# A recommendation tower: an eleventh table looked up by matmul, its first table in four pieces, and three units moved between the outputs of layer 2

## The diff under test

Table 5 joins table 4 in the last group, so eleven tables are looked up and fifteen gathered, the last unit of a tile has three, and the units hold other tables. The first table comes in four pieces on two queues, and its high and low halves are multiplied by halves, with the ids of later tables spread between them. The ids are spread by matmuls over 125 rows (ten or eleven with ids, the rest zeros) instead of ten, behind four matmuls on zeros; three matmuls on zeros before the first lookup and five before the dot products of tile 1 are gone. The memset of xT's padding moves from VectorE's start to behind group 1. Units 11, 14 and 15 are transposed between the two outputs of layer 2, and layer 3 of tile 1 goes behind the dot products of tile 3.

```diff
-HOT_GROUPS = [[1], [0, 9], [12, 16], [17, 19], [22, 25], [4]]
+HOT_GROUPS = [[1], [0, 9], [12, 16], [17, 19], [22, 25], [4, 5]]
-UNITS = [[2, 3, 5, 6], [7, 8, 10, 11], [13, 14, 15, 18], [20, 21, 23, 24]]
+UNITS = [[2, 3, 6, 7], [8, 10, 11, 13], [14, 15, 18, 20], [21, 23, 24]]
-DENSE_SLOT = 27
+DENSE_SLOT = 19
+    PIECES = [(0, 2), (2, 5), (5, 8), (8, 10)]
...
-        pick = sb("pick", [NT, NT], fp32r)
+        pick = sb("pick", [RP, NT], fp32r)
+        ids_r = lo[0][:, PC[0]:PC[0] + B // D, :].rearrange("p c d -> p (c d)")
...
sync:
             load_first(sp, 1)
+            load_first(sp, 3)
...
tensor:
-            def look_up_first():
+            def look_up_first(part, half):
                 n = PC[0]
+                for c in range(half * n // 2, half * n // 2 + n // 2):
+                    if part is hi:
+                        pe.wait_ge(one_hot_ready, c + 1)
+                        pe.wait_ge(hi_ready, [i for i, (a, e) in enumerate(PIECES) if a <= c][-1] + 1)
+                    elif c == half * n // 2:
+                        pe.wait_ge(lo_ready, half + 1)
...
-            pe.wait_ge(ident_ready, 1)
-            spread_ids(0, AT_ONCE)
-            stay_warm(ps_big[:, 0, :].rearrange("p (a b) -> p a b", b=P), 3)
-            look_up_first()
-            spread_ids(AT_ONCE, NT)
+            stay_warm(ps_big[:, 0, :].rearrange("p (a b) -> p a b", b=P), 4)
+            spread_ids(0, 5)
+            look_up_first(hi, 0)
+            look_up_first(lo, 0)
+            spread_ids(5, 8)
+            look_up_first(hi, 1)
+            spread_ids(8, NT)
+            look_up_first(lo, 1)
+            pe.wait_ge(ident_ready, 1)
             transpose_dense()
...
             transpose_unit(8)
-            stay_warm(ps_t[1], 5)
             dot_products(1)
             layer1(0)
             transpose_unit(9)
             transpose_unit(10)
-            layer2(0)
+            layer2(0, [0])
             transpose_unit(11)
+            layer2(0, [1])
             dot_products(2)
...
-            layer2(1)
+            layer2(1, [0])
             transpose_unit(14)
+            transpose_unit(15)
+            layer2(1, [1])
+            dot_products(3)
             layer3(1)
-            transpose_unit(15)
-            dot_products(3)
             layer1(2)
...
vector:
-            nc.vector.memset(xT[:, :, SLOTS:], 0.0).then_inc(xT_padded, 1)
+            for t in range(TILES):
+                last = copy(ids_r[:, bass.ts(t, P)], still[0:RP, :])
...
             for c in range(PC[0]):
-                if c in (7, 8):
-                    take_lo(0, 0, c - 7)
+                if c in (4, 8):
+                    take_lo(0, 0, c // 8)
                 build(0, c)
...                                             # behind group 1's one-hots:
+            nc.vector.memset(xT[:, :, SLOTS:], 0.0).then_inc(xT_padded, 1)
...
+            take_over(2, 1)
             take_unit(13)
-            take_over(2, 1)
+            take_unit(15)
             relu2(1)
...
scalar:
             load_first(act, 0)
-            move_ids(0, 4)
-            round_hi(0)
-            move_ids(4, 5)
+            load_first(act, 2)
+            move_ids(0, 1)
+            round_first(0)
+            round_first(1)
+            move_ids(1, 3)
+            round_first(2)
+            round_first(3)
+            move_ids(3, 5)
             round_hi(1)
...
+            take_over(2, 3)
             take_unit(12)
-            take_over(2, 3)
+            take_unit(14)
             relu2(1)
-            take_unit(14)
```

More of the change, by code:

```diff
@@ L85, in dlrm_tower @@
     LAST = NG - 1
+    PIECES = [(0, 2), (2, 5), (5, 8), (8, 10)]
+    assert PC[0] == PIECES[-1][1]
     HALF = B // 2
@@ L133, in dlrm_tower @@
         row_no = sb("row_no", [P, sum(KINDS)])
-        ids_int = sb("ids_int", [NT, B], int32)
-        ids_r = sb("ids_r", [NT, B], fp32r)
-        pick = sb("pick", [NT, NT], fp32r)
+        ids_int = denseT.rearrange("p t b -> p (t b)")[0:NT, :].bitcast(int32)
+        pick = sb("pick", [RP, NT], fp32r)
         ids_b = sb("ids_b", [RP, NT, B], mybir.dt.int16)
@@ L149, in flat @@
             return bank.rearrange("p a b -> p (a b)")
-        ps_ids = [flat(ps_m[0]), flat(ps_m[1]), flat(ps_t[0]), flat(ps_t[1]), ps_big[:, 1, :], ps_big[:, 2, :],
+        ps_ids = [flat(ps_m[0]), flat(ps_m[1]), flat(ps_t[0]), ps_big[:, 1, :], flat(ps_t[1]), ps_big[:, 2, :],
                   ps_big[:, 3, :]]
@@ L182, in dlrm_tower @@
         ids_in = sem("ids_in")
+        ids_padded = sem("ids_padded")
         ids_rounded = sem("ids_rounded")
@@ L189, in dlrm_tower @@
         dense_moved = sem("dense_moved")
-        first_in = [sem(f"first_in{h}") for h in range(2)]
+        first_in = [sem(f"first_in{h}") for h in range(len(PIECES))]
         table_in = [sem(f"table_in{j}") for j in range(NT)]
@@ L230, in move_unit @@
             t, k = divmod(s, NU)
-            dst = xT[:, bass.ts(t, P), UNIT_SLOTS[k]:UNIT_SLOTS[k] + 4]
-            return copy(dst, ps_t[s % 2].rearrange("p v b -> p b v"))
+            n = len(UNITS[k])
+            dst = xT[:, bass.ts(t, P), UNIT_SLOTS[k]:UNIT_SLOTS[k] + n]
+            return copy(dst, ps_t[s % 2][:, 0:n, :].rearrange("p v b -> p b v"))
         def gram_columns(j, columns, c_rows):
@@ L258, in load_tables, with load_first, hi_done @@
                     queue.dma_start(raw[p][a:e, i], rows[a:e]).then_inc(table_in[j], 16)
-        def load_first(queue, half):
-            n = PC[0] // 2
+        def load_first(queue, piece):
+            first, end = PIECES[piece]
             rows = tables[HOT_GROUPS[0][0]].rearrange("(p c) d -> p c d", c=PC[0])
             for a, e in ((0, SPLIT), (SPLIT, RP)):
-                queue.dma_start(raw[0][a:e, 0, half * n:half * n + n], rows[a:e, half * n:half * n + n]
-                                ).then_inc(first_in[half], 16)
+                queue.dma_start(raw[0][a:e, 0, first:end], rows[a:e, first:end]).then_inc(first_in[piece], 16)
+        def hi_done(j, half):
+            return 2 * j + half + 1 + (len(PIECES) - 2) if j > 0 else (2, 4)[half]
         block = ctx.enter_context(nc.Block())
@@ L320, in spread_ids @@
                     wait(pe, ids_moved, j - AT_ONCE + 1)
-                    nc.tensor.matmul(ps_ids[j % AT_ONCE][0:RP, :], pick[:, j:j + 1].to_broadcast([NT, RP]), ids_r[:, :],
+                    nc.tensor.matmul(ps_ids[j % AT_ONCE][0:RP, :], pick[:, j:j + 1].to_broadcast([RP, RP]), ids_r[:, :],
                                      start=True, stop=True).then_inc(ids_spread, 1)
-            def look_up_first():
+            def look_up_first(part, half):
                 n = PC[0]
[L326 to L337, removed]
+                for c in range(half * n // 2, half * n // 2 + n // 2):
[4 more added lines that the diff above has]
+                        pe.wait_ge(lo_ready, half + 1)
+                    last = nc.tensor.matmul(ps_big[:, 0, :], part_of(part, 0, 0, c), one_hot[:, c // 2, c % 2, :],
+                                            start=(part is hi and c == 0), stop=(part is lo and c == n - 1))
+                    if part is lo and c % 2 == 1 and c < n - 1:
+                        last.then_inc(one_hot_used, 1)
+                if part is lo and half == 1:
+                    last.then_inc(group_sums, 1)
             def look_up(p):
@@ L345, in look_up @@
                     if c == 0:
-                        pe.wait_ge(hi_ready, 2 * TABLES_TO[p])
+                        pe.wait_ge(hi_ready, hi_done(TABLES_TO[p] - 1, 1))
                         pe.wait_ge(lo_ready, 2 * TABLES_TO[p])
@@ L360, in look_up_half @@
                     pe.wait_ge(group_moved, LAST - 1)
-                    pe.wait_ge(hi_ready, 2 * NT)
+                    pe.wait_ge(hi_ready, hi_done(NT - 1, 1))
                     pe.wait_ge(lo_ready, 2 * NT)
@@ L378, in transpose_dense @@
                 pe.wait_ge(dense_in, 16)
-                pe.wait_ge(ids_moved, 4)
+                pe.wait_ge(ids_moved, 5)
                 for t in range(TILES):
@@ L446, in layer1, with layer2 @@
                     last.then_inc(h1_sums[o], 1)
-            def layer2(t):
+            def layer2(t, outputs=range(OC2)):
                 if t == 0:
                     pe.wait_ge(w2_in, 32)
-                for o in range(OC2):
+                for o in outputs:
                     for c in range(OC1):
@@ L473, in stay_warm @@
             def stay_warm(where, n):
-                if where is ps_t[1]:
-                    pe.wait_ge(xT_act, moved_by_act(NU * 2))
                 for i in range(n):
                     nc.tensor.matmul(where[:, i % 2, :], still[:], still[:], start=True, stop=True)
-            pe.wait_ge(ident_ready, 1)
-            pe.wait_ge(still_ready, 1)
-            spread_ids(0, AT_ONCE)
-            stay_warm(ps_big[:, 0, :].rearrange("p (a b) -> p a b", b=P), 3)
-            look_up_first()
-            spread_ids(AT_ONCE, NT)
+            pe.wait_ge(still_ready, 1)
```

(43 more changed lines are left out.)

## The program it belongs to

```python
e = jnp.stack([tbl_0[ids[:, 0]], ..., tbl_25[ids[:, 25]]], axis=1)        # 512 x 26 x 128
all_vecs = jnp.concatenate([dense[:, None, :], e], axis=1)               # 512 x 27 x 128
interactions = jnp.einsum('bnd,bmd->bnm', all_vecs, all_vecs)
z = jnp.concatenate([dense, interactions[:, rows, cols]], axis=1)        # the 351 pairs n < m
h = jnp.concatenate([z, dense], axis=1)                                  # 512 x 607
h = jnp.maximum(h @ W_top1 + b_top1, 0.0)                                # 512
h = jnp.maximum(h @ W_top2 + b_top2, 0.0)                                # 256
y = h @ W_top3                                                           # 1
```

## Where the time went without the edit

| what | value |
|---|---|
| time, median of 3 runs | 115.31 us (114.91 to 115.88) |
| the profiled execution: its time, its span | 115.74 us, 113.6 us |
| mean granted TensorE clock | 0.97 |
| busy: PE, DVE, ACT, POOL | 90%, 65%, 49%, 58% |

### One profiled run, no edit

One profiled execution on the slowest core, in us unless ns is written; L12 is line 12 of the kernel. 1 busy time (PEld: TensorE's weight loads), 2 busy tenths in 40 slices (PEclk: granted clock), 3 DMA queues, 4 the chain that ended last, 5 costly groups with the idle time before them and its releaser, 6 DMA issues.

```text
span 113.6 us, 2567 instructions
## 1 busy us (share of the span) xinstructions
PE 101.7 (90%) x1034; PEld 89.9 (79%) x1034; DVE 73.4 (65%) x173; ACT 56.0 (49%) x132; POOL 66.3 (58%) x72
## 2 busy tenths in 40 slices
PE   0999999989999999999988999799992399999992
PEld 0777778768888888999978999698980299999970
DVE  4499999999999999970590496307771100793120
ACT  2874748999196270551593476206571000764111
POOL 2787867777777777777777777767776000000000
PEclk9999999999999999999999999999999656999999
DMA  2999999999999411222222212212211000000000
GB/s 40 278 250 247 249 255 254 250 249 225 245 376 290 133 46 46 55 58 55 55 55 61 52 46 59 62 46 52 66 49 46 23 6 0 0 0 6 0 0 1
DMA packets 6239, 12.17 MB, mean 107 GB/s; under 512 B 2794, under 2 KB 3306, under 8 KB 6100
## 3 DMA queue, kind: packets, MB, share of 16 engines
q1 hardware_dynamic: 4006, 7.48, 26.5%
q0 software_dynamic: 2048, 4.20, 14.7%
q10 hardware_dynamic: 174, 0.34, 1.0%
HBM read 12.01 MB, written 0.00 MB: 106 GB/s over the span
## 4 chain that ended last, share of the span: by engine, by line
PE 67%; DVE 22%; DMA 4%; POOL 2%; issue 2%; ACT 1%; DVEq 0%
PE ps_big L351 19%; PE ps_big L420 16%; PE ps_m L444 13%; DVE one_hot L544 11%; PE ps_t L398 6%; DVE lo L551 6%; PE ps_m L457 5%; PE ps_m L442 4%; POOL vecs L308 2%; DMA vecs<-in_tbl,idx 2%; PE ps_big L371 2%; DVE table_mem L242 2%; DVE table_mem L249 2%; DMA ids_int<-in_hot_ids 2%; DVE xT L232 1%
## 5 line engine op out<-in xcount | busy, mean ns | idle before, releaser
L308 POOL DMA_INDIRECT vecs<-in_tbl,idx x64 | 65.4, 1022 | 20.5 <-issue 18.6
L544 DVE TENSOR_SCALAR one_hot<-ids_b,row_no 125x1024 fp32r<-125x1024 int16 (+2 forms) x62 | 33.5, 591 | 1.6 <-ACT ids_b L704 1.6
L351 PE MATMUL ps_big<-one_hot,hi 125*128 125x512 f32 x64 | 25.3, 395 | 0.4 <-DVE lo L551 0.4
L351 PE MATMUL ps_big<-one_hot,lo 125*128 125x512 f32 x64 | 24.9, 390 | 0.0
L420 PEld LDWEIGHTS ps_big<-xT 128*64 128x64 f32 x512 | 17.4, 152 | 3.5 <-DVE xT L232 2.2
L420 PE MATMUL ps_big<-xT 128*64 128x54 f32 x512 | 18.0, 234 | 2.5 <-DVE xT L232 1.6
L242 ACT COPY table_mem<-ps_big 30x128 f32<-30x128 f32 x32 | 8.3, 258 | 23.6 <-PE ps_big L420 23.1
L242 DVE COPY table_mem<-ps_big 30x128 f32<-30x128 f32 x32 | 9.0, 282 | 15.3 <-PE ps_big L420 14.7
L678 ACT CAST hi<-table_mem 125x512 fp32r<-125x512 f32 (+1 forms) x20 | 11.7, 658 | 10.7 <-PE ps_big L351 5.3
L444 PE MATMUL ps_m<-table_mem 128*128 128x128 f32 x128 | 16.9, 275 | 0.0
L444 PEld LDWEIGHTS ps_m<-table_mem 128*128 128x128 f32 x128 | 15.6, 192 | 0.0
(11 more groups left out here) (62 smaller groups left out, 91.6 us busy)
## 6 DMA issues: line engine op xcount, KB each, us to landing
table_mem<-in_tbl SPq DMA_DIRECT2D x8, 448.0 KB
vecs<-in_tbl,idx POOLq DMA_INDIRECT x64, 2.6
table_mem<-in_w_pairs SPq DMA_DIRECT2D x1, 1024.0 KB, 12.7
table_mem<-in_tbl SPq DMA_DIRECT2D x1, 560.0 KB
table_mem<-in_W_top SPq DMA_DIRECT2D x2, 256.0 KB, 9.1
table_mem<-in_W_top SPq DMA_DIRECT2D x1, 512.0 KB, 12.4
table_mem<-in_tbl SPq DMA_DIRECT2D x8, 52.0 KB
table_mem<-in_tbl SPq DMA_DIRECT2D x1, 280.0 KB
```

The costliest lines, as they stand in the source:

```text
L308: nc.gpsimd.indirect_dma_start(vecs[:, t % 2, COLD.index(f), :], None, tables[f], bass.IndirectOffsetOnAxis(ap=idx[:, t, f:f + 1].bitcast( ...
L351: last = nc.tensor.matmul(ps_big[:, 2 * (p % 2) + i, :], part_of(part, p, i, c), hot[:, i, :], start=(c == 0 and part is hi), stop=(c == P ...
L544: nc.vector.tensor_scalar(dst, src, row, None, ALU.is_equal).then_inc(one_hot_ready, 1)
```

## Expected

TensorE bounds, VectorE as tight before 23.3 us; about 3 us late until unit 11, 4.9 ahead after the last dot products, less 0.5 for layer 3: -4.4, 115.3 to 110.9 us, range 109.6 to 112.4.

## On the chip

Faster: a run takes 2.8% less time than it did.

| | before | after |
|---|---|---|
| time, median of 10 runs | 115.33 us (114.65 to 115.88) | 111.89 us (111.81 to 112.63) |
| ratio, 95% interval | | 0.9717 (0.9688 to 0.9747) |
| the profiled execution: time, span | 115.74, 113.6 | 112.33, 110.4 |
| mean granted TensorE clock | 0.97 | 1.00 |

The kernel is 2.8% faster, 3.4 us. The forecast was 110.9 (109.6 to 112.4); the time lies inside the range, 1.0 us above the forecast. Beside the experiments the kernel before ran 14 times more, twice at the full clock, at 111.02 and 110.68 us, and otherwise at 113.9 to 116.0 us with a mean clock of 0.97 to 0.985, so the experiments are compared with each other and with the 115.3 above.

The account below looks back on a forecast made before the run.

Parts of the forecast that it names:

- The cause: Last dot products: four gathers fewer remove the 3.25 us wait and the low clock, 4.9 us ahead at their end.
- The price of the lookups: Last group's half lookups: the eleventh table adds 2.40 us each, the first counted +2.4, the second, mostly hidden, +0.3.
- The new order: Unit 11's copy hidden under layer 2's second output, -0.7; unit 15's hidden too; layer 3 of tile 1 costs 0.5.
- The front: Ahead of group 2's low parts: moved memset of 0.91 us, less the first table's earlier start, +0.6.
- The last gather: Before unit 15: four gathers fewer, 0.94 + 0.30 us each, land the last at about 84.2 instead of 89.16.
- the gathers would swallow any lead won in front: Old front, eleven tables, new order: last gather lands near 88.4, TensorE waits 1 to 2 us, 111.5 to 112.2 us.

## Afterwards

### Why the prediction was right, and where a term was off

**The cause, right.** The kernel before lost its time at the end: TensorE stood 3.25 us for the last gathered unit and 0.78 us for its copy, and then ran the last dot products in 5.95 us instead of 3.94, in slices in which the page shows the granted clock at 6, 5 and 6 tenths. The prediction said that four gathers fewer would take this wait away and the low clock with it, and that this is worth more than the lookups that the eleventh table adds. Measured: with the table alone put in, the kernel took 111.49 us, clock 1.0, last dot products 3.94 us; with the new order alone it took 115.42 us, with a wait of 4.04 us and dot products of 5.06 us. The main cause of the 3.4 us is the eleventh table, through the gather wait and the clock. In the profile before, the granted clock was 0.50 between 92 and 94 us, which is the 1.2 GHz level, and 1.00 again from 96 us on. That TensorE's clock has two levels, 1.2 and 2.4 GHz, and is set by how busy the engine was, is what the Trainium skill says (TensorE: Matmul & The Clock Gate, Part 1: The HAM clock gate); the traces agree: in the two profiled kernels with the gather wait the slow dot products stand right behind the idle, and in the six profiles without it there are none.

**What was gained is the clock and the wait, not shorter work.** In two of its 24 executions the kernel before kept the full clock, and these took 111.02 and 110.68 us, less than any execution of the changed kernel (111.81 and up). The low clock accounts for about 2.5 of the 4.7 to 5.1 us that separate them from the profiled execution of 115.74 us (dot products of 5.95 instead of 3.94 us, four transposes of 1.11 instead of 0.60); what was shorter besides, the gather wait perhaps, no trace shows. The changed kernel is not wholly free of it either: one of its executions had a mean clock of 0.985 and took 112.53 us.

**The price of the lookups, right.** The two half lookups of the last group were forecast at 2.40 us more each, the first on the path and the second hidden but for 0.3. The first grew from 2.40 to 4.80 us; behind the second, tile 1's dot products start 9.3 us after tile 0's, where it was 9.2 us before (64.14 less 54.83, and 59.99 less 50.83).

**The new order, right within a few tenths.** The copy of unit 11 was to be hidden for 0.7 us and that of unit 15 too, with layer 3 costing 0.5 in exchange. Putting the old order back into the changed kernel cost 1.2 us, with two bare copies of 0.65 us back in the trace. The forecast had no term for the copy of unit 12, which TensorE now waits for in front of unit 14, 0.48 us.

**The front, mis-sized: this is the step that failed.** The prediction had "+0.6" for the moved memset less what the earlier first table gives back. Group 2's lookup started at 25.16 us instead of 23.30, +1.86, and that is about the whole miss of 1.0 us: TensorE is 4.0 us late at the first dot products where 2.8 was implied, and 3.7 us ahead at the end of the last where 4.9 was forecast. With the old front under eleven tables and the new order, group 2 started at 23.80 us and the kernel took 110.84 us, 1.05 us less than the changed kernel. So 1.36 of the 1.86 us belong to the new front, which gives nothing back, and the other 0.5, for which the forecast had no term, is there with the old one too. These are single profiles: with the new front and the old order at the end group 2 started at 24.59 us, 0.4 earlier than in the changed kernel's profile by the same view.

Two chains hold group 2 in the changed kernel and reach it together. The first is ScalarE's: two more transfers on its queue push its table load and with it the first id copy from 3.9 to 4.33 us; it takes up the second table of group 2 2.3 us later than before (19.85 against 17.51), and the copies of the last three ids stand behind it in ScalarE's order. The second is VectorE's: from the first of the six one-hots ahead of group 2's low parts to the first of these it needs 4.94 us (15.28 to 20.22), with the memset between, where it needed 3.99 (14.52 to 18.51), so 0.95 of the 1.7 us by which its last low part is late are the memset's. Loading the first table in two pieces instead of four brought the tables early again and the kernel still took 112.51 us, with group 2 at 25.14: the same 4.95 us were still on VectorE. With both undone group 2 came 1.36 us earlier. Moving the memset alone was not tried; with four pieces the id copies, which end at 24.39, would still stand in front.

**The last gather, wrong, at no cost.** The prediction had the last gather landed at about 84.2 us, 5 us earlier than before, because four gathers fewer save 1.24 us each. It landed 2.6 us earlier, at 86.6. In the chain of waits before, the time to landing runs from the start of the issue, and the last gather after takes as long, 2.5 us:

```profile
86.64 2.52 DMA vecs<-in_tbl,idx
```

```profile
84.09 0.94 POOL L315 DMA_INDIRECT vecs<-in_tbl,idx  x1 [0.30 <-issue]
```

The other 2.4 us went where VectorE now builds one-hots of 125x512 instead of 125x256 and makes four low parts instead of two: the seven gathers from 43.9 us on took 12.7 us there and 10.3 before. GpSimd's timeline in it, after:

```profile
45.74 1.22 POOL L315 DMA_INDIRECT vecs<-in_tbl,idx  x1 [0.30 <-issue]
47.26 1.66 POOL L315 DMA_INDIRECT vecs<-in_tbl,idx  x1 [0.30 <-issue]
49.23 1.19 POOL L315 DMA_INDIRECT vecs<-in_tbl,idx  x1 [0.30 <-issue]
```

and before:

```profile
45.15 0.94 POOL L308 DMA_INDIRECT vecs<-in_tbl,idx  x1 [0.30 <-issue]
46.40 1.12 POOL L308 DMA_INDIRECT vecs<-in_tbl,idx  x1 [0.30 <-issue]
...
49.21 0.94 POOL L308 DMA_INDIRECT vecs<-in_tbl,idx  x1 [0.31 <-issue]
```

TensorE came to units 14 and 15 at 87.66, 1.1 us behind the landing, so nothing was lost. The gathers alone wouldn't have done it: before, TensorE came to unit 15 at 85.96, 0.6 us ahead of the new landing, and the added lookups are part of why it now comes later. That the gathers would swallow any lead won in front was tested with the old front under eleven tables and fell: leaving the last three gathers out saved 0.28 us.

### What to carry to other kernels

Moving work onto the busiest engine can pay when it removes the last wait of that engine on a slow one: 4.8 us of lookups, half of them in idle time, bought off a 3.25 us wait that also cost the clock of what followed. Such a wait goes from both sides: with the table alone the last gather landed 1.6 us earlier and TensorE came for it 2.5 us later. Price a wait with the slower stretch behind it, and check it by trying the halves of a change alone: here the table alone gave everything and the rewritten front cost a microsecond. In an engine's order, one more transfer or memset ahead of what others wait for costs its length if the engine has no idle there (0.95 us for the memset of 0.91), and where two engines are late together, relieving one of them brings nothing.

### What the runs showed of the hardware

- A gather's issue on GpSimd takes 0.94 us once VectorE has built its last one-hot (the last 23 of the changed kernel), though copies out of PSUM keep VectorE 21% to 85% busy there; 1.02 us nearly all through the stretch in which VectorE builds one-hots of 125x1024; and 1.04 to 1.66 us while it works on 125x512 one-hots and low parts. The Trainium skill (SBUF — State Buffer, SBUF: two separate sides) has VectorE and GpSimd arbitrate for a shared port, on which descriptors of GpSimd's transfers wait; the direction agrees, but no run here changed VectorE's work alone to show it.
- The same tables come later when the first one is cut in four: ScalarE takes up the second of group 2 at 18.55 and 19.85 us in the two kernels with four pieces, at 15.94 to 17.51 in those with two.
- The time from a gather's issue to its landing, 2.5 us, holds the 0.94 us of the issue: the last gather before was issued at 86.64 and landed at 89.16.
- A transfer issue holds ScalarE's queue for about 0.4 us, and its table load of 1.28 us starts only behind the last one (2.17 us with three issues, 3.04 with five).
